# Making the cells' composite weights inside the GRU stage, with the time loop written out

## What was changed

The stage `cell_weights_stage` is dropped, and its work is done inside `gru_stage`. TensorE makes one composite product, its bias product and one fill in the slot of the fourth step of the first 18 groups, in place of two fills. ScalarE, not VectorE, reads them out of PSUM with the scaling, in the third step of the next group. GpSimd makes the scaled copies `edge`, `turn` and `edge_bias` at the start of the stage. All 128 steps of the GRU are written out on all engines; there is no loop left in the stage. The order of the DMAs is as before.

```diff
         def run(eng, step):
-            for k in range(UNROLL_T):
-                step(k, k, k // AHEAD)
-            with eng.Fori(0, P // UNROLL_T - 2) as i:
-                for k in range(UNROLL_T):
-                    step(i * UNROLL_T + (UNROLL_T + k), k, i * 2 + (2 + k // AHEAD))
-            for k in range(UNROLL_T):
-                t = P - UNROLL_T + k
-                step(t, k, t // AHEAD)
+            for at in range(P):
+                step(at, at % UNROLL_T, at // AHEAD)
...
                     pre(t + (AHEAD - which), 1 - parity, which)
+                elif which == 3 and g < 3 * CELLS:
+                    past(pe, product_read, g)
+                    weight = w(("Wq", "Wk", "Wv")[g % 3], g // 3 * P, P)
+                    pe.matmul(ps[:, COND, 0:P], w("WeT", g * P, P), weight, start=True, stop=True)
+                    pe.matmul(ps[:, COND, P:P + 1], weight, w("be", g, 1), start=True, stop=True).then_inc(product_done, 1)
+                    fill_clock(pe, core, 1)
                 else:
                     fill_clock(pe, core, 2)
...
+                if k % AHEAD == 2 and 1 <= g <= 3 * CELLS:
+                    act.wait_ge(product_done, g)
+                    act.activation(comp[:, g - 1, :], ps[:, COND, 0:P], ACT.Copy, scale=w("ew", g - 1, 1))
+                    act.activation(comp_bias[:, g - 1:g], ps[:, COND, P:P + 1], ACT.Copy,
+                                   scale=w("ew", g - 1, 1)).then_inc(product_read, 1)
                 act.wait_ge(cand_done, t + 1)
...
+        @block.gpsimd
+        def _(pool):
+            wait_pack(pool, core, 5)
+            for c in range(CELLS):
+                pool.tensor_scalar(edge[:, c, :], w("We", c * P, P), w("ew", 3 * c, 1), None, ALU.mult)
+                pool.tensor_scalar(turn[:, c, :], w("Wo", c * P, P), w("act", c, 1), None, ALU.mult)
+                pool.tensor_scalar(edge_bias[:, c:c + 1], w("be", 3 * c, 1), w("ew", 3 * c, 1), None,
+                                   ALU.mult).then_inc(scaled, 1)
+            pool.wait_ge(scaled, CELLS)
...
-        cell_weights_stage(core, *tiles)
-        attention_stage(core, "cells", NB // 2 * CELLS, PAIRS * CELLS, 8, cell_attention(core, *tiles), next_load=next_load)
+        gru_stage(core, tiles, gru_load)
+        attention_stage(core, "cells", NB // 2 * CELLS, PAIRS * CELLS, 8, cell_attention(core, *tiles))
```

More of the change, by code:

```diff
@@ L1865, in _, with gru_stage @@
             wave_loop(dve, body)
-def gru_stage(core, next_load=None):
+def gru_stage(core, tiles, next_load=None):
+    comp, comp_bias, edge, edge_bias, turn = tiles
     nc, w, ps, const = core.nc, core.pack(5), core.ps, core.const
@@ L1882, in gru_stage @@
              "zc_ready", "h_ready", "zeroed", "cond_done", "shift_ready", "negated_ready", "shift_set"])
+        product_done, product_read, scaled = map(sem, ["product_done", "product_read", "scaled"])
         block = ctx.enter_context(nc.Block())
@@ L2836 @@
 CELLS, MAX_PREV, PAIRS = 6, 5, 4
[L2839 to L2872, removed]
 def cell_attention(core, comp, comp_bias, edge, edge_bias, turn):
@@ L2948, in cell_attention, with gru_and_cells @@
     return cfg
-def layer2_cells(core, next_load=None):
+def gru_and_cells(core, gru_load):
     nc = core.nc
@@ L3269, in program @@
                                                              next_load=lambda sp: load_pack(sp, core, dram, 5)))),
-            (5, lambda: gru_stage(core, lambda sp: load_pack(sp, core, dram, 6))),
-            (5, lambda: layer2_cells(core)),
+            (5, lambda: gru_and_cells(core, lambda sp: load_pack(sp, core, dram, 6))),
             (6, lambda: modulated_stage(core)),
```

## What the kernel has to compute

```python
def step(h, xs):                       # GRU, 128 steps, batch 32
    xzt, xrt, xht = xs
    z = sigmoid(xzt + h @ U_z + vz)
    r = sigmoid(xrt + h @ U_r + vr)
    hh = tanh(xht + r * h @ U + vh)
    h_new = (1.0 - z) * h + z * hh
...
for c in range(6):                     # cells, 8 heads
    q = ew[c, 0] * (nodes[in_q] @ We[eq] + be[eq])
    k = ew[c, 1] * (nodes[in_k] @ We[ek] + be[ek])
    v = ew[c, 2] * (nodes[in_v] @ We[ev] + be[ev])
    o = _mha(q, k, v, Wq[c], Wk[c], Wv[c], Wo[c])
    nodes[c] = act_w[c] * o + q
```

## The kernel as it stood

| | |
|---|---|
| median of 3 runs | 4294.35 us (4294.1 to 4295.57) |
| the profiled execution | 4305.52 us, its span 4303.7 us |
| TensorE busy | 4083.9 us, 95% |
| VectorE, ScalarE, GpSimd busy | 56%, 43%, 18% |
| mean granted TensorE clock | 0.974 of full speed |
| GRU, 2391.0 to 2652.6 us | 261.6 us |
| cell weights, 2652.6 to 2671.85 us | 19.25 us |

### Profiler output for the unedited kernel

One profiled execution on the slowest core, in us unless ns is written; L12 is line 12 of the kernel. 1 busy time (PEld: TensorE's weight loads), 2 busy tenths in 40 slices (PEclk: granted clock), 3 DMA queues, 4 the chain that ended last, 5 costly groups with the idle time before them and its releaser, 6 DMA issues. The chain is left out here.

```text
span 4303.7 us, 115425 instructions
## 1 busy us (share of the span) xinstructions
PE 4083.9 (95%) x40334; PEld 2865.8 (67%) x40334; DVE 2391.9 (56%) x7246; ACT 1869.9 (43%) x4927; POOL 766.8 (18%) x3212
## 2 busy tenths in 40 slices
PE   8999999999999999999899998999999798989999
PEld 5555776778787455555555677887877455666666
DVE  5775664555555788887455344666666564531111
ACT  3343443333332466565233332666666453233333
POOL 1111221000000477675122000111111210000000
PEclk9999999999999999999899998999999998989999
DMA  1000000000000000000000000000000100000000
GB/s 58 0 0 27 1 0 27 1 0 0 0 0 11 1 2 2 1 1 1 36 0 0 4 0 1 3 3 3 3 3 3 56 0 1 0 1 6 5 2 8
DMA packets 4237, 28.99 MB, mean 7 GB/s; under 512 B 448, under 2 KB 960, under 8 KB 2496
## 3 DMA queue, kind: packets, MB, share of 16 engines
q1 hardware_dynamic: 3920, 24.97, 1.5%
HBM read 22.87 MB, written 2.10 MB: 6 GB/s over the span
## 5 line engine op out<-in xcount | busy, mean ns | idle before, releaser
L593 DVE TENSOR_REDUCE cells_row_max<-banks 128x4 f32<-128x512 f32 x384 | 238.5, 684 | 161.8 <-PE banks L386 161.8
L2391 ACT ACTIVATE experts_hidden<-banks,weights 128x512 f32<-128x512 f32 x256 | 175.8, 687 | 262.9 <-PE banks L2333 261.3
L2341 PEld LDWEIGHTS banks<-weights,experts_hidden 128*128 128x128 f32 x2048 | 238.6, 192 | 30.1 <-issue 30.1
L2411 DVE SCALAR_TENSOR_TENSOR experts_acc<-banks,experts_gate,experts_acc 128x128 f32<-128x128 f32 x224 | 63.1, 345 | 348.3 <-PE banks L2341 348.3
L2333 PE MATMUL banks<-act_a,weights 128*128 (+1 forms) x512 | 245.1, 610 | 11.1 <-PEq L101 10.6
L530 ACT ACTIVATE cells_probs<-banks 128x512 f32<-128x512 f32 x384 | 198.3, 602 | 94.9 <-PE banks L426 90.0
L2341 PE MATMUL banks<-weights,experts_hidden 128*128 128x128 f32 x2048 | 238.8, 274 | 0.0
L593 DVE TENSOR_REDUCE attn_row_max<-banks 128x4 f32<-128x512 f32 x256 | 159.0, 684 | 134.6 <-PE banks L386 134.6
L2609 ACT ACTIVATE lin_context_turned<-banks 128x256 f32<-128x256 f32 x128 | 49.2, 384 | 403.7 <-PE banks L2561 403.7
L1573 ACT ACTIVATE wave_hidden_turned<-banks,weights 128x128 f32<-128x128 f32 x512 | 207.0, 460 | 37.3 <-PE banks L1517 34.2
L530 ACT ACTIVATE attn_probs<-banks 128x512 f32<-128x512 f32 x384 | 198.3, 602 | 29.5 <-PE banks L426 29.5
(11 more groups left out here) (552 smaller groups left out, 9948.2 us busy)
## 6 DMA issues: line engine op xcount, KB each, us to landing
weights<-in_p SPq DMA_DIRECT2D x1, 2894.5 KB, 16.0
weights<-in_p SPq DMA_DIRECT2D x1, 2894.0 KB, 9.5
weights<-in_p SPq DMA_DIRECT2D x2, 1396.0 KB, 7.6
x_res<-in_x SPq DMA_DIRECT2D x1, 2048.0 KB, 11.5
weights<-in_p SPq DMA_DIRECT2D x2, 1024.0 KB, 14.5
out_x<-x_res SPq DMA_DIRECT2D x8, 256.0 KB, 2.0
weights<-in_p SPq DMA_DIRECT2D x1, 1836.0 KB, 11.3
weights<-in_p SPq DMA_DIRECT2D x1, 1835.5 KB, 7.2
```

The source lines that it names most:

```text
L593: dve.tensor_reduce(mt[:, 4 * g:4 * g + 4], bank, AX_X, ALU.max).then_inc(s["max_ready"], 1)
L2341: last = pe.matmul(ps[:, OUT + e % 2, t * P:(t + 1) * P], hs[:, e % 2 * DEPTH + f, t * P:(t + 1) * P], w("W2", (e * DEPTH + f) * P, P), st ...
L2391: act.activation(hs[:, e % 2 * DEPTH + f, :], ps[:, f % 2, :], ACT.Gelu, bias=w("b1", j, 1)).then_inc(s["h_ready"], 1)
```

## On the chip

The edit hardly moved the run time (-0.43%).

| | before | changed |
|---|---|---|
| median | 4296.07 us (4294.1 to 4301.32, 6 runs) | 4277.89 us (4276.71 to 4280.03, 6 runs) |
| ratio | 1 | 0.9957, 95% interval 0.9944 to 0.9970 |
| profiled execution, its span | 4305.52, 4303.7 us | 4280.03, 4278.2 us |

What follows compares the result with a forecast made beforehand. It took GRU as bound by a serial chain of dependent work and the weight stage as standing whole between barriers. Terms -18.4 - 2.9 + 2.2 + 0 + 0.2 + 0 = -18.9 us gave 4275.4 us, range 4268 to 4283.

Steps and rivals of the forecast that it cites:

- rival A: Whole kernel: the summed terms, small ones within bounds, some 1.5 us for moved later loops; 4271 to 4279 us, chance 0.64.
- Part 1: Between GRU and the cells' attention: the weight stage goes, only one barrier of about 0.9 us stays; gain 18.4 us.
- Part 2: GRU's loop: 14 boundary pitches of 2.13 us become 1.92, straight code costs nothing; gain 2.9 us.
- Part 3: GRU's fill slot on TensorE: product, bias product and one fill delay the candidate in 18 groups; cost 2.2 us.
- slack of 0.11 us: GRU's fill slot: TensorE may stay busy about 0.11 us longer, until the candidate's own first weights are in, without delay.
- Part 4: GRU's third step of a group: two ScalarE evacuations fit in idle time before the tanh; cost zero, at most 0.9 us.
- Part 5: GRU's start: GpSimd's scaled copies finish under the opening fills, disturbing only VectorE's prologue; cost 0.2 us.
- Part 6: Opening of the cells' attention: TensorE's clock starts cold as before; zero change.
- Rival B: Opening of the cells' attention stays warm, saving half of 7.62 us of PE work; 4268 to 4271.6 us, chance 0.12.
- C: Attention's opening stays cold longer, or GRU's slot costs in full; up to 4283 us, chance 0.16.
- D: GRU's straight code arrives late, 15 fetch stalls of 3.91 us; slower, 4334 us, chance 0.04.
- E: Whole kernel: no gain that can be told, from a few fetch stalls or lost ScalarE cover; 4286 to 4303 us, chance 0.04.

Runs made afterwards that it cites:

- experiment 2: The kernel before with only GRU's loop written out: ratio 0.9995 against the kernel before; first to last state 243.65 us instead of 246.63.
- experiment 6: The changed kernel with GRU steps 80 to 119 put back in a loop of 5 iterations: 4280.92 us, timed once, no ratio.
- experiment 3: The changed kernel without the one fill beside each product: 4275.19 us, ratio 0.9944 against the kernel before.
- experiment 5: The changed kernel with two fills beside each product in place of one: 4278.9 us, timed once, no ratio.
- experiment 7: The changed kernel with the 18 scaled copies on VectorE instead of GpSimd: ratio 0.9958 against the kernel before.
- experiment 1: The changed kernel again, no edit: 4276.53 us against 4297.74 us for the kernel before, ratio 0.9950.
- experiment 8: The changed kernel without the fill in the slots and with 16 fills at the start of the cells' attention: 4276.2 us, ratio 0.9951 against the kernel before.
- experiment 9: The kernel before against itself, no edit: ratio 0.9999.

## Looking back

### Why the prediction was right, and where not

The forecast of 4275.4 us and its range of 4268 to 4283 held; the mechanism was rival A, though nothing was seen of the 1.5 us that A kept for later loops whose code moves. Point by point:

**Part 1, the stage (18.4 forecast).** 19.29 became 0.80: 18.5 us. What the prediction did not see is that the term is no constant. The stage took 17.70, 19.29 and 20.34 us in three profiles, and 0.80 or 0.81 us remain in every profile of a kernel without it, so its removal is worth 16.9 to 19.5 us, by the point at which TensorE's clock falls in it. The forecast came within 0.1 us because it was read from the very profile that it is compared with. No run removes the stage alone; the term is read from the traces.

**Part 2, the loop (2.9).** 2.98 us in experiment 2, and 5 x 0.21 back in experiment 6. The straight code cost nothing, as the earlier trace rows said; the Trainium skill's rule in "Runtime: NRT & Kernel Launch", section "Instruction fetch mechanics" (sequential code is fetched ahead), fits the pitches of experiment 2, none of which is over 1.93.

**Part 3, the slot: mis-sized.** Forecast 0.125 us in each of 18, 2.2 us; measured 0.054 (1.970 against 1.916), 1.0 us by the pitches and 0.76 by experiment 3. The step that failed is "loads from 2646.99 are through at 2647.44, the fill's load takes 0.11, its product runs 2647.55 to 2647.76". I charged every load in full, 0.11 us, also where the product between two loads is a single column. An fp32 product goes in two passes, each with its load. For the composite product the passes are 0.11 us apart, as charged. For the bias column (all its passes in the changed kernel, view by line; the first pass takes 0.17 us and the second 0.25) they are not:

```profile
L1959 PE MATMUL banks<-weights x36: 169/210/251, 2409.0 to 2540.2; 128*128 128x1 f32 x36
```

Its row in the slot above starts at 2416.68 and is 0.28 us long, so the second pass starts 0.28 - 0.25 = 0.03 us behind the first, in place of 0.11. The fill's product so comes 0.08 us sooner than forecast (0.37 in place of 0.45), and the candidate's is late by 0.05 and not by 0.125. That is the bound that part 3 named (the single column lets the array drain sooner), and it came in part. Whether a load or its pass of 128 columns sets the other steps, no run here tells, since both take 0.11 us; that the fill counts with its 0.21 us and not with its load's 0.11 is what experiment 5 shows. The slack of 0.11 us, read off the loop boundary, was right: 0.58 us of slot less 0.53 free is the 0.05, and with a second fill 0.80 less 0.53 is the 0.27 of experiment 5's pitches (2.19 against 1.92).

**Part 4, ScalarE (0).** Right: the tanh kept its place with 0.08 or 0.09 us to spare, the second evacuation overlapping the first by 0.11.

**Part 5, GpSimd (0.2).** It was 0: with the same state of the clock the stretch is as long with the copies as without (experiment 7). The copies of 128x128 took 0.60 to 0.64 us each, below the bound of 0.716 used. The page "GPSIMD Engine Reference" of the Trainium skill (section "Key points"; the section 7 that the prediction names with it treats other things) speaks of twice VectorE's time for elementwise work; the trace agrees, with 0.64 against 0.28 us for the same copy (`cellw_edge`, in the changed kernel and in experiment 7), and as the sum had it, off the path.

**Part 6, the clock (0).** The attention's first product did start at half clock, as said, in all seven profiles that have the change and no fills at that place. (The fall in the kernel before was misread a little: a mean of 0.78 over the slice 2656 to 2657 puts it at 2656.56, not 2656.4.) Then the moment at which it rose varied: 3 us behind that product in the changed kernel's first profile, with a second fall 7 us later, and about 9 us in experiment 1, as forecast. The fall, the rise and the second fall (windows, columns as above):

```profile
2652.00:2653.00 1.00, 0.00 (x0) 0.00 (x0) 0.00 (x0) 0.00 (x0) 0.94 (x6) 0.88 0.00 0
2656.00:2657.00 1.00, 0.23 (x2) 0.00 (x0) 0.41 (x1) 0.67 (x2) 0.00 (x0) 0.91 0.00 0
2663.00:2664.00 1.00, 1.00 (x36) 1.00 (x32) 0.00 (x0) 0.98 (x1) 0.00 (x0) 0.50 0.08 16
```

The early rise did not pay: the opening took 26.6 us in the four profiles with the early rise and the second fall, and 26.15 to 26.17 us in the six with one low stretch. Rival B's price, half of the 7.62 us of PE work, was too high: with the clock full throughout (experiment 8) the opening gained 2.0 us. TensorE waits there for the other engines as well: behind the first product its waits for GpSimd and ScalarE add up to 2.7 us in the profile before and to 4.3 us in experiment 8, so 1.6 of the 3.8 us became waiting.

**Rivals C, D and E** did not come. No product of GRU's steps waited on issue (D). What C feared from the slot was excluded by the 0.05 us, and a long cold opening did not appear in any of the profiles taken.

**The sum with measured terms** is -18.5 - 2.9 + 1.0 = -20.4 us, or -18.8 with the stage as experiment 9 has it, and three comparisons gave 18.2, 21.2 and 19.7 us by medians. GRU by itself (the first two rows of the table) went from 261.13 us to 259.07 in experiment 1, 2.1 less where 0.5 was forecast. The misses were small beside the stage, and the largest (part 3) made the forecast too careful. That the first comparison (18.2) came so near to the forecast's 18.9 is in part luck, as the spread of the three shows. The remark that the profiled execution's 11.2 us over the median have nothing to do with the change also held: GRU's start alone lay between 2381.1 and 2391.4 us over the profiles, though the code ahead of it is the same.

### What to carry to other kernels

The work here depends on weights alone. In a stage to itself it cost its whole length; in the gaps of a serial chain it cost 1.0 us in place of 18.5. When something is put into such a gap, add up the steps from one product's start to the next as the trace has them (0.11 us for a pass of 128 columns, 0.03 for the single column's second pass, 0.21 for a fill), and compare the sum with the time at which the next product's own weights can be in. Price an edit of this size by cutting both profiles at common instructions, and take more than one profile of each: GRU's stretch repeated within 0.2 us, while the weight stage differed by 1.6 us between two profiles of the same kernel and their spans by 9 us.

### What the runs showed of the hardware

- A loop boundary cost 0.21 us in a loop whose body is eight steps, in the first place (14 of them) and in another (5 of them), against a wait of 3.91 us at the boundary of the much longer body in the cells' attention.
- The same code behind the same barrier met a fall of the clock at 1, 3 or 7 us into its products in three profiles, and the stage's length followed, 20.34, 19.29 and 17.70 us.
- At one loop boundary of the cells' attention the clock stayed low for 6.8 us in six profiles and for 3.4 us in six others, and the cells' stretch from first output to last was 630.2 to 631.4 us in the first six, 629.0 to 629.3 in the others.
- The second fp32 pass of a single column started 0.03 us behind the first, where passes of 128 columns start 0.11 us apart.
- 16 fills that kept TensorE at work to the attention's first product did keep the clock full up to it in both profiles; in one of them the clock fell 9 us later, in the other it did not.
